# Expert stages: transposes of the second half behind its dot products, transfers spaced, another order in the opening

**Profiler page.** One profiled execution on the slowest core, in us unless ns is written; L12 is line 12 of the kernel. 1 busy time (PEld: TensorE's weight loads), 2 busy tenths in 40 slices (PEclk: granted clock), 3 DMA queues, 4 the chain that ended last, 5 costly groups with the idle time before them and its releaser, 6 DMA issues. The chain is left out here.

```text
span 3955.3 us, 79090 instructions
## 1 busy us (share of the span) xinstructions
PE 3690.7 (93%) x27416; PEld 3206.7 (81%) x27416; DVE 3255.2 (82%) x7738; ACT 2747.0 (69%) x7878; POOL 2457.3 (62%) x2330
## 2 busy tenths in 40 slices
PE   6999999999779999999998699999999978999989
PEld 5888888888668888888887488888888867898878
DVE  7999999999668888888876799999999957756677
ACT  5677776777379999999996577777677737632166
POOL 6777787777355465555541678777787736511366
PEclk8999999999889999999998799999999998999999
DMA  4555555555500000000000456555555552421442
GB/s 106 114 121 120 116 118 114 116 118 115 113 26 13 18 18 23 13 23 13 23 7 12 111 114 123 117 118 116 114 118 118 115 108 88 128 97 59 129 147 91
DMA packets 190349, 343.11 MB, mean 87 GB/s; under 512 B 14816, under 2 KB 138112, under 8 KB 189952
## 3 DMA queue, kind: packets, MB, share of 16 engines
q0 software_dynamic: 55296, 201.35, 27.0%
q1 hardware_dynamic: 134656, 136.71, 10.8%
HBM read 80.06 MB, written 56.62 MB: 35 GB/s over the span
## 5 line engine op out<-in xcount | busy, mean ns | idle before, releaser
L302 POOL TENSOR_TENSOR f_grid<-f_ex 128x1024 f32<-128x1024 f32 x512 | 1088.8, 2168 | 10.5 <-DVE f_q L720 9.8
L1542 ACT ACTIVATE a_ex<-a_p_s,a_mneg 128x128 f32<-128x128 f32 x2048 | 730.1, 408 | 91.7 <-DVE a_mneg L1596 91.7
L711 DVE SCALAR_TENSOR_TENSOR f_p_u<-f_grid,f_te,f_p_dot 128x1024 f32<-128x1024 f32 x512 | 655.5, 1280 | 55.2 <-PE f_p_dot L106 54.4
L720 DVE SCALAR_TENSOR_TENSOR f_q<-f_p_u,f_rz,f_grid 128x1024 f32<-128x1024 f32 x512 | 655.6, 1280 | 4.8
L312 POOL DMA_DIRECT2D f_q<-f_q x384 | 364.6, 950 | 426.7 <-DMA f_q<-f_q 267.9
L1542 ACT ACTIVATION_READ_ACCUMULATOR a_ex<-a_p_s,a_mneg 128x1 f32 x2048 | 505.2, 247 | 0.0
L448 PE MATMUL f_p_y<-f_wdn,f_hs 128*128 128x256 f32 x2048 | 484.2, 385 | 0.7 <-DVE f_yt L736 0.5
L453 PE MATMUL f_p_y<-f_eup,f_wT 128*128 128x256 f32 x2048 | 472.9, 379 | 0.0
L448 PEld LDWEIGHTS f_p_y<-f_wdn,f_hs 128*128 128x128 f32 x2048 | 378.7, 192 | 48.5 <-issue 1.6
L453 PEld LDWEIGHTS f_p_y<-f_eup,f_wT 128*128 128x128 f32 x2048 | 379.8, 190 | 46.6
L1596 DVE TENSOR_REDUCE a_mneg<-a_p_s 128x4 f32<-128x512 f32 x512 | 335.6, 677 | 6.2 <-PE a_p_s L1396 6.2
(11 more groups left out here) (645 smaller groups left out, 11086.8 us busy)
## 6 DMA issues: line engine op xcount, KB each, us to landing
f_q<-f_q POOLq DMA_DIRECT2D x384, 512.0 KB, 4.7
x_f<-f_yt SPq DMA_DIRECT2D x64, 256.0 KB, 2.4
f_xt<-x SPq DMA_DIRECT2D x32, 256.0 KB, 5.9
a_xt<-x_f SPq DMA_DIRECT2D x16, 512.0 KB, 3.8
x_a<-a_yt SPq DMA_DIRECT2D x16, 512.0 KB, 3.0
f_xt<-x_a SPq DMA_DIRECT2D x32, 256.0 KB, 5.6
c_xt<-x_f SPq DMA_DIRECT2D x16, 512.0 KB, 4.7
x_c<-c_yt SPq DMA_DIRECT2D x16, 512.0 KB, 3.1
```

The costliest lines, as they stand in the source:

```text
L302: g_grid.mark(pool.tensor_tensor(grid[v][:, hd, :].rearrange("p (i j) -> p i j", i=XROWS), sx[:, hd, :].unsqueeze(2).to_broadcast([P, XROW ...
L711: d_mask.mark(dve.scalar_tensor_tensor(out=p_u[:], in0=grid[v][:, hd, :], scalar=te[:, v, hd, TOP - 1:TOP], in1=p_dot[:], op0=ALU.is_ge, o ...
L720: d_mul.mark(dve.scalar_tensor_tensor(out=q[v][:, hd, :], in0=p_u[:], scalar=rz[:, v, hd:hd + 1], in1=grid[v][:, hd, :], op0=ALU.mult, op1 ...
L1542: last = act.activation(ex[t.step % 2][:, i, n, :], p_s[i][:, n, :], ACT.Exp, bias=mneg[:, i, n:n + 1], accum_out=z[t.step % 2][:, i, n:n ...
```

**Old kernel.**

- time, median of 3 runs: 3949.49 us (3948.3 to 3952.45)
- profiled execution, its own time: 3957.12 us
- span of the profile: 3955.3 us
- mean granted clock of TensorE: 0.973
- TensorE busy: 3690.7 us (93%)
- VectorE busy: 3255.2 us (82%)
- ScalarE busy: 2747.0 us (69%)
- GpSimd busy: 2457.3 us (62%)
- accumulating transfers of q: 384, 512 KB each, 4.7 us from issue to landing (median)

**Reference program.**

```python
q = einsum('btd,ed->bte', hidden, W_q)              # 4 heads, two halves of 64
sim = einsum('pbthn,hkpn->pbthk', q, keys)          # 64 keys a half
sx, ix = top_k(sim[0], 8); sy, iy = top_k(sim[1], 8)
scores, pk = top_k(sx[..., :, None] + sy[..., None, :], 8)   # over 64 pairs
indices = take_along_axis(ix[..., :, None] * 64 + iy[..., None, :], pk)
w = silu(einsum('btd,bthkd->bthk', hidden, down_embed[indices]) * softmax(scores))
experts = einsum('bthk,bthkd->btd', w, up_embed[indices])    # 1024 experts
dense = silu(hidden @ W_up.T) @ W_down.T
x = x + 0.5 * (dense + experts)                     # hidden = layernorm(x)
```

**Modification.** On TensorE the first of the second half's two groups of transposes goes from ahead of `similar(t + 2, 1)` to behind `dots(t, 1)`, and the dense matmuls stand between the two groups; ScalarE's copy of the first goes behind `back(t, 0)`. On GpSimd the transfers of the first half are issued one grid product earlier (the first), and ahead of the second half's first grid product (the third). In the opening ScalarE makes all four high parts first, the low parts of wup go from VectorE to GpSimd, and the steps of the first two turns are put in another order on all four engines.

```diff
--- before.py
+++ after.py
@@ -211,8 +211,8 @@
         p_y = m.psum("p_y", V, D)
 
         s_raw = [m.sem(f"s_raw{n}") for n in range(2 * DC)]
-        s_id, s_q, s_e, s_z, s_fold, s_ws, s_hi, s_lo = (
-            m.sem(k) for k in ("s_id", "s_q", "s_e", "s_z", "s_fold", "s_ws", "s_hi", "s_lo"))
+        s_id, s_q, s_e, s_z, s_fold, s_ws, s_hi, s_lo, s_up = (
+            m.sem(k) for k in ("s_id", "s_q", "s_e", "s_z", "s_fold", "s_ws", "s_hi", "s_lo", "s_up"))
         s_ld = [m.track(f"s_ld{k}", inc=16) for k in range(8)]
         s_st = [m.track(f"s_st{k}", inc=16) for k in range(2)]
         norm = Norm(m, V, lambda t: xt[t.step % 8], half)
@@ -332,13 +332,24 @@
                     g_shift.wait(pool, t, "product", alone=True)
                     g_shift.mark(pool.tensor_scalar(shift[:, k, 1, :], shift[:, k, 0, :], -1.0, None, ALU.mult), "shift")
 
+                def lower(n):
+
+                    k, t, c = split[n]
+                    pool.wait_ge(s_hi, n + 1)
+                    pool.tensor_tensor(t[1][:, c, :], raw[n], t[0][:, c, :].bitcast(F32), ALU.subtract).then_inc(s_up, 1)
+
                 pool.wait_ge(s_z, 2)
                 root(first)
                 root(first + 1)
+                lower(2)
+                lower(3)
+                scores(first, 0, (0,))
                 pairs(first, 0)
-                scores(first, 0, range(HEADS))
+                scores(first, 0, (1,))
                 pairs(first, 1)
+                scores(first, 0, (2,))
                 root(first + 2)
+                scores(first, 0, (3,))
                 scores(first, 1, range(HEADS))
 
                 def step(t):
@@ -347,9 +358,10 @@
                     if (t - 1).exists():
                         summed(t - 1, 1, 2)
                     if after:
-                        scores(t + 1, 0, (0, 1))
+                        scores(t + 1, 0, (0,))
                     summed(t, 0, 0)
                     if after:
+                        scores(t + 1, 0, (1,))
                         pairs(t + 1, 0)
                         scores(t + 1, 0, (2,))
                     clamps(t, 0)
@@ -359,11 +371,9 @@
                     tails(t, 1)
                     if (t + 3).exists(last=count):
                         root(t + 3)
-                    if after:
-                        scores(t + 1, 1, (0,))
                     summed(t, 0, 2)
                     if after:
-                        scores(t + 1, 1, (1,))
+                        scores(t + 1, 1, (0, 1))
                     summed(t, 1, 0)
                     if after:
                         pairs(t + 1, 1)
@@ -465,12 +475,12 @@
                 pe.wait_ge(s_ws, 2)
                 similar(first, 0)
                 similar(first, 1)
+                turn_h(first + 1)
                 pe.wait_ge(s_lo, DC)
                 dots(first, 0)
-                turn_h(first + 1)
                 similar(first + 1, 0)
                 similar(first + 1, 1)
-                pe.wait_ge(s_lo, 2 * DC)
+                pe.wait_ge(s_up, DC)
                 pe.wait_ge(s_e, 16 * 2)
 
                 def step(t):
@@ -487,14 +497,13 @@
                     if later:
                         similar(t + 2, 0)
                     hidden(t, 1)
-                    if before:
-                        turn_w(t - 1, 1, 0)
                     if later:
                         similar(t + 2, 1)
                     dots(t, 1)
                     if before:
+                        turn_w(t - 1, 1, 0)
+                        dense(t - 1, 1, 0)
                         turn_w(t - 1, 1, 1)
-                        dense(t - 1, 1, 0)
                         dense(t - 1, 1, 1)
                         experts(t - 1, 1, 0)
                     hidden(t, 2)
@@ -512,7 +521,6 @@
                     experts(end, 0, k)
                 for k in range(2):
                     turn_w(end, 1, k)
-                for k in range(2):
                     dense(end, 1, k)
                 for k in range(2):
                     experts(end, 1, k)
@@ -590,19 +598,17 @@
                     act.copy(t[0][:, c, :], raw[n]).then_inc(s_hi, 1)
 
                 normed(first)
+                for n in range(2 * DC):
+                    upper(n)
                 turn_h(first)
                 act.wait_ge(s_fold, 1)
                 act.copy(ws[0][:].rearrange("p c n -> p (c n)"), p_dot[:]).then_inc(s_ws, 1)
-                upper(0)
-                upper(1)
+                normed(first + 1)
                 similar(first, 0)
+                exps(first, 0)
                 similar(first, 1)
-                exps(first, 0)
+                turn_h(first + 1)
                 exps(first, 1)
-                upper(2)
-                upper(3)
-                normed(first + 1)
-                turn_h(first + 1)
                 similar(first + 1, 0)
                 similar(first + 1, 1)
                 exps(first + 1, 0)
@@ -621,11 +627,11 @@
                         similar(t + 2, 0)
                     third(t, 0)
                     hidden(t, 1)
-                    if before:
-                        turned(t - 1, 1, 0)
                     if later:
                         similar(t + 2, 1)
                     back(t, 0)
+                    if before:
+                        turned(t - 1, 1, 0)
                     if later:
                         exps(t + 2, 0)
                     if before:
@@ -746,23 +752,21 @@
                 dve.memset(kt, 0.0).then_inc(s_z, 1)
                 dve.memset(half[:], -0.5).then_inc(s_z, 1)
                 front(first)
+                front(first + 1)
+                lower(0)
+                lower(1)
                 turned(first)
                 dve.wait_ge(s_ws, 1)
                 dve.tensor_tensor(ws[1][:].rearrange("p c n -> p (c n)"), p_dot[:],
                                   ws[0][:].rearrange("p c n -> p (c n)").bitcast(F32), ALU.subtract).then_inc(s_ws, 1)
-                lower(0)
-                lower(1)
                 lowest(first, 0)
+                maxes(first, 0, range(3 * HEADS))
                 lowest(first, 1)
-                front(first + 1)
-                maxes(first, 0, range(3 * HEADS))
-                lower(2)
-                lower(3)
+                turned(first + 1)
                 best(first, 0)
                 inverse(first, 0)
                 maxes(first, 1, range(3 * HEADS))
                 front(first + 2)
-                turned(first + 1)
                 best(first, 1)
                 inverse(first, 1)
                 lowest(first + 1, 0)
```

**Effect.** The kernel after takes 3883.18 us (median of 4 runs, 3882.03 to 3888.49), that before 3950.97 us in the same rounds (4 runs, 3948.3 to 3953.13).

A forecast was written before the change was run, and what follows sets the result against it. GpSimd's cycle was to become the limit at 30.7 us a turn, taken as 30.9 for friction: 0.8 us in 62 turns is 50 us, plus 8 us for the opening, 58 us in sum, so 3891 us; range 3865 to 3930.

The forecast's parts named there:

- TensorE's wait of 1.2 us at the second half's transposes: TensorE's one regular wait in a turn, for a q transfer: 26.8 us over 22 turns; VectorE's wait mostly follows from it.
- 4 us of matmuls: Six matmuls of similarities and twelve of dot products, needing no transfer, put ahead of the transposes to cover 1.2 us.
- GpSimd has a cycle of its own: GpSimd's turn, second half's first transfer to the next turn's: allows 30.7 us after the change and becomes the limit.
- 12.5 us with its landings: GpSimd from second half's first transfer to its third, with 3.13 and 2.09 us idle for landings, left by the change.
- 19.2 us to the next turn: GpSimd's work from second half's third transfer to the next turn's first, of which 1.01 us is a wait.
- a wait of 1.01 us: GpSimd's wait before the first half's second transfer, removed by issuing the first transfer one grid product earlier.
- TensorE would need 30.5 us a turn and VectorE 30.1: Both engines' turns after the change, about; VectorE's is 31.7 us less its waits.
- the opening is worth 8 us, 4 a stage: Start of both stages: GpSimd's last four grid products end near 42.5 in place of 46.5 us.
- ScalarE's copy behind the clamped tail: Slower case: the second half's copy holds TensorE's next transposes 1.6 us a turn, about 3974 us; chance of slower 0.06.

**Why the prediction came true, and where it was wrong.**

The forecast was 3891 us, the time 3883: 67 us faster, of which 51 to 54 in the turns of the two expert stages (0.83 and 0.91 us a turn) and 13 to 16 in their openings.

**Main cause.** In a turn the three transfers that sum the second half's heads follow each other, each waiting for the one before to land, and a circle through them sets the turn: from the second half's first transfer to its third, and on through GpSimd's and ScalarE's work to the next turn's first. The first part fell from a mean of 12.1 us to 11.4 (200 to 900 us) and the second stayed at 19.6, and the turn fell from 31.72 to 30.89 us. The part fell because its first transfer landed 5.4 us after its issue in place of 6.3. It now goes out 5.5 us behind the transfer before it, which has landed by then, in place of 3.2, and 1.1 us behind the turn's output store in place of beside it.

This needs two moves at once. With the transposes moved alone the gap stayed at 3.2 us, the landing at 6.35, and the kernel took 3948.75 us (ratio 0.9993). With the transfers reordered alone the store stayed beside the transfer, the landing took 6.0 us, and the kernel 3933.22 us (0.9954). With the new transposes and opening but the old transfers the landing took 6.4 us and the kernel 3941.32 (0.9953); the transfers on top of that brought 3883. With either of the two moved transfers put back alone the gap was 4.3 or 4.6 us, the landing took 5.5 us, and most of the gain stayed: 3882.24 us with the third one back, 3893.68 with the first. That two moves are needed is shown by these runs; that they work by this landing is read from their traces, as no run changed the gap or the store alone.

**That TensorE's wait of 1.2 us at the second half's transposes sets the turn together with GpSimd, and that 4 us of matmuls cover it**: it was covered, as no wait for a transfer is left on TensorE between 200 and 900 us, but it was no limit. The moved transposes took that wait away by themselves and the turn stayed at 31.56 us; 5.8 us of waiting for transfers came up at the first half's transposes, and VectorE's wait for the dot products behind them rose from 11.6 to 25.1 us.

**That GpSimd has a cycle of its own, 12.5 us with its landings and 19.2 us to the next turn, which becomes the limit at 30.7 us once a wait of 1.01 us is gone**: right that a cycle through these transfers is the limit, and 0.8 us a turn came out as forecast, but by luck, as both parts were wrong. The 19.2 us, from the second half's third transfer to the next turn's first, did not become 18.2. The wait of 1.01 us went, and in its place GpSimd waited for ScalarE at the end of the stretch, in every turn: it took 19.2 us in 13 of 21 turns before and up to 21.8 in the others (mean 19.6), and 19.6 in every turn after. The prediction took the stretch for GpSimd's alone, but ScalarE's work behind the clamped tail, 10.6 us without a gap, fills its second half. The 12.5 us, which the change was said to leave, is where the gain came from. It was read from one turn with a slow landing (7.3 us); the mean was 12.1 before and 11.4 after. The two errors nearly cancel: 30.9 us either way. Halving one grid product of GpSimd left the turn at 30.8 us, since that product stands at a place where GpSimd waits for a landing anyway.

**That TensorE would need 30.5 us a turn and VectorE 30.1, both under the limit**: right that both lie under it. With four matmuls a turn left out (1.1 us of busy time) the turn didn't move (30.79 us) and TensorE waited for VectorE. With 1.1 us of VectorE's work left out too it fell to 30.54, and that 0.2 us stands in the landings again (the second half's first transfer landed in 5.1 us), while the stretch of 19.6 us stayed. The distance to the limit is small all the same: VectorE has 30.0 us of work and small gaps and 0.9 us of waits (20.3 us in the 22.7 turns of 700 us; before it was 30.1 and 1.7).

**That the opening is worth 8 us, 4 a stage, by the end of GpSimd's grid products**: too small, and read off the wrong engine. The products ended at 44.9 us where 42.5 was estimated and 46.5 was before, 1.6 us earlier; but VectorE's first mask began at 35.97 in place of 45.48, and the first store came 9.0 us earlier in the first stage and 6.7 in the second. With the opening alone the kernel took 3940.47 us, ratio 0.9968, 13 us.

**That ScalarE's copy behind the clamped tail could hold TensorE by 1.6 us a turn and make the kernel slower**: the wait exists and is small. TensorE waited for that copy 4.9 us in 22 turns after the change (7.1 with the transposes moved alone), 0.2 us a turn. What the prediction named there, ScalarE held behind the clamped tail that waits for GpSimd, is nevertheless part of the circle that sets the turn: ScalarE waits for that product in all 23 turns, 40.6 us, where it was 6.5 before.

**What to carry to other kernels.**

A wait that is covered needn't be the one that sets the turn: here TensorE's wait went and the same edit was worth nothing alone, and by the ratios some 35 us beside a reordering on another engine (if the other two parts multiply, which wasn't tried). Try such moves together before one of them is dropped. Taking work away from an engine shows whether that work, at that place, is on the path; here the work taken from the fullest engine (TensorE, 98% busy), from VectorE and from GpSimd was not. Then look for a stretch that takes the same time in every turn: here it led across GpSimd and ScalarE, and what varied with the turn was a landing. And read a cycle from many turns; the single turn that was read had a slow transfer in it.

**What the runs showed of the hardware.**

The accumulating transfer of 512 KB, SBUF to SBUF, lands 4.5 us after its issue at best and 4.8 us in the median of the first stage (200 to 900 us, kernel after), but up to 6.4 us there and 7.3 before; the slow one before, issued at 512.79, went out beside the output store (512.94) and the next load (513.35) and 2.9 us behind the transfer before it, and the following transfer had to wait until 520.20. In every turn before, the second half's first transfer went out within 0.2 us of a store; it landed in 6.3 us in the mean of the 22 turns between 200 and 900 us, and the other five of a turn in 4.55 to 4.9. In the Trainium skill, the page DMA: Bandwidth & Descriptors, section on the anatomy of one DMA, fits a GpSimd-issued transfer as 2.0 us plus the bytes over 436 GB/s, an estimate of 3.2 us for 512 KB; the measured 4.5 to 4.8 for this accumulating kind is longer, and the measurement decides. The instruction itself shows 0.88 us on GpSimd's timeline. Perfetto Trace Analysis in the Trainium skill, section on the GpSimd-issued DMA instruction, says that the profile's span ends when the descriptors are generated and not when the data has moved; the trace agrees that the data lands later than the span's end, since the wait that ends with the landing comes some 4 us after the span's end.

A TensorE that is busy for 432.7 of 440 us had 1.1 us a turn to give away: left out, the time became waits for VectorE.
